# A relu mixture of experts: router's weights multiplied into the hidden rows, the experts summed in one PSUM bank

**Profiler page.** How to read it: one execution, slowest core, us unless ns; L and a number is a source line. 1 busy time by engine, 2 the same in 40 slices (tenths; PEclk the granted TensorE clock), 3 DMA queues, 4 the chain that set the end, 5 groups by cost and what they waited for, 6 DMA issues and landing times. The chain is left out here.

```text
span 1828.9 us, 37607 instructions
## 1 busy us (share of the span) xinstructions
PE 1480.1 (81%) x11614; PEld 1149.2 (63%) x11614; DVE 1300.8 (71%) x4152; ACT 975.6 (53%) x2017; POOL 855.7 (47%) x1432
## 2 busy tenths in 40 slices
PE   5999948966998998888885888888666999999830
PEld 3666638955777777555553555555466898888630
DVE  4999952267877776688875888888555688887522
ACT  2888835556343333577772877788433444444310
POOL 2456653375100000233325777898545555665426
PEclk9999978989899999699995999999878899999975
DMA  6777126611000000000000000000075000000043
GB/s 209 239 259 249 42 68 207 184 49 37 1 2 1 1 1 1 7 9 9 9 3 1 1 2 1 6 9 7 23 208 174 14 14 14 20 21 18 25 141 89
DMA packets 60977, 108.56 MB, mean 59 GB/s; under 512 B 11716, under 2 KB 49749, under 8 KB 59989
## 3 DMA queue, kind: packets, MB, share of 16 engines
q1 hardware_dynamic: 54644, 93.67, 16.3%
q0 software_dynamic: 6144, 12.60, 2.3%
HBM read 89.72 MB, written 52.17 MB: 78 GB/s over the span
## 5 line engine op out<-in xcount | busy, mean ns | idle before, releaser
L717 DVE TENSOR_REDUCE parts<-PS 128x8 fp32r<-128x1024 f32 x192 | 234.2, 1220 | 42.8 <-PE PS L463 38.7
L955 ACT ACTIVATE P<-PS 128x1024 f32<-128x1024 f32 x192 | 198.3, 1033 | 67.3 <-PE PS L478 67.2
L932 ACT CAST qS<-PS 32x512 fp32r<-32x512 f32 x384 | 220.9, 575 | 8.3 <-PE PS L430 4.9
L1799 DVE SCALAR_TENSOR_TENSOR X<-PS,wt,X 128x128 f32 (+1 forms) x480 | 134.5, 344 | 46.2 <-PE PS L1642 39.9
L1931 ACT ACTIVATE P<-PS,w_f_b 128x512 f32<-128x512 f32 x128 | 88.0, 687 | 143.1 <-PE PS L1623 141.3
L279 POOL TENSOR_TENSOR ve<-mv,eps_t 128x1 f32<-128x1 f32 x160 | 31.7, 198 | 265.2 <-DVE mv L275 262.5
L1642 PEld LDWEIGHTS PS<-w_f_w,P 128*128 128x128 f32 x1024 | 129.6, 192 | 39.9 <-issue 28.0
L1642 PE MATMUL PS<-w_f_w,P 128*128 128x128 f32 x1024 | 141.5, 282 | 13.8 <-DVE X L1799 12.0
L430 PE MATMUL PS<-ident_r,parts 128*128 128x128 f32 x768 | 126.7, 293 | 30.2 <-issue 25.8
L478 PE MATMUL PS<-qS,kS 128*128 128x512 f32 x384 | 147.2, 438 | 1.0 <-ACT P L955 0.8
L430 PEld LDWEIGHTS PS<-ident_r,parts 128*128 128x128 f32 x768 | 105.8, 201 | 54.4 <-issue 43.2
(11 more groups left out here) (303 smaller groups left out, 4283.7 us busy)
## 6 DMA issues: line engine op xcount, KB each, us to landing
P<-in_f_blob SPq DMA_DIRECT2D x12, 578.0 KB
Y<-in_f_blob SPq DMA_DIRECT2D x11, 578.0 KB
ctxT<-in_ctxT SPq DMA_DIRECT2D x128, 48.0 KB
tok<-hs SPq DMA_DIRECT2D x46, 128.0 KB, 3.1
hs<-yo SPq DMA_DIRECT2D x46, 128.0 KB, 4.0
P<-in_f_blob SPq DMA_DIRECT2D x12, 450.0 KB
Y<-in_f_blob SPq DMA_DIRECT2D x11, 450.0 KB
w_f_w<-in_f_w SPq DMA_DIRECT2D x2, 1024.0 KB, 5.6
```

What stands on the lines that cost most here:

```text
L717: e.tensor_reduce(parts[:, it.s, 0, 8 * half:8 * half + 8, 3, 0], S_ps[:, :, :].rearrange("p i (j t) -> p (i j) t", t=T), AXX, ALU.max)\
L932: m = e.copy(qS[r, it.s % 2, :, j, :], TP[0][r, :].rearrange("p (g t) -> p g t", g=4))
L955: e.activation(P[:, it.s % 2, 8 * half:8 * half + 8, :].rearrange("p h t -> p (h t)"), ST_ps[:, :, :].rearrange("p j n -> p (j n)"), ACT.E ...
L1799: m = e.scalar_tensor_tensor(out=X_s, in0=rows, scalar=wt[:, b, s, x:x + 1], in1=X_s, op0=ALU.mult, op1=ALU.add)
```

**Timings so far.**

| what | before |
|---|---|
| time, median of 3 runs | 1837.8 us (1833.06 to 1839.59) |
| span of the profiled execution | 1828.9 us |
| busy TensorE / VectorE / ScalarE / GpSimd | 81 / 71 / 53 / 47 % of the span |
| the mixture's stage, from the attention's last addition to the last addition | 453.6 to about 725.5 us |
| TensorE busy in the stage, 500 to 600 us | 91.19 us, granted clock 1.00 |
| VectorE / ScalarE / GpSimd busy in the same 100 us | 76.51 / 38.61 / 7.18 us |

**Reference program.**

```python
h = layernorm(x)                                   # 4096 rows of 128
p = softmax(h @ router_W + router_b)               # 15 experts
w = where(in_top3(logits), p, 0)                   # 12 of 15 weights are 0
y = relu(h @ sW1 + sb1) @ sW2 + sb2                # the shared expert, weight 1
for e in range(15):
    y += w[:, e:e+1] * (relu(h @ eW1[e] + eb1[e]) @ eW2[e] + eb2[e])
x = x + y
```

**Patch.** The stage is written anew as `mixture`. The second product now has the weights as the stationary operand, on fp32r high and low parts: three matmuls of 512 columns, and all 16 experts of a group accumulate in one PSUM bank. The router's weights must therefore be in the hidden rows before the product: they are turned, stored to DRAM, and read back by DMA as one row per expert spread over 128 partitions; VectorE multiplies. The weighted rows are rounded (ScalarE for even experts, VectorE for odd ones) and GpSimd subtracts for the low part. The sum of a group is copied, turned back and added to x once per group. Both weight matrices are loaded and split during the attention stage ahead, by ScalarE and GpSimd. The next masked attention clears `qS` with two memsets on GpSimd.

```diff
-                def y(g, b, x):
...
-                    for s in range(RING):
-                        for t in range(tiles):
...
-                            m = e.matmul(YP[(n_steps * b + x) % 2][:, s * T:(s + 1) * T], lhs, w2[:, x, t * D:(t + 1) * D],
-                                         start=(t == 0), stop=(t == tiles - 1))
-                def add(g, b, x):
...
-                    for s in range(RING):
...
-                            m = e.scalar_tensor_tensor(out=X_s, in0=rows, scalar=wt[:, b, s, x:x + 1], in1=X_s,
-                                                       op0=ALU.mult, op1=ALU.add)
+                def y(k):
+                    g, n = k // NX, order[k % NX]
+                    e.wait_ge(s_lo, at(s_lo, k + 1))
+                    e.matmul(SUM[g % 2], w2H[:, n, :], gH[k % 4], start=False, stop=False)
+                    e.matmul(SUM[g % 2], w2L[:, n, :], gH[k % 4], start=False, stop=False)
+                    e.matmul(SUM[g % 2], w2H[:, n, :], gL[k % 4], start=False, stop=(k % NX == NX - 1))\
+                     .then_inc(s_y, 1)
+            def high_rows(e, k):
...
+                if k % 2 == 0:
+                    e.copy(gH[k % 4], gW[k % 3]).then_inc(s_hiA, 1)
+                else:
+                    e.tensor_copy(gH[k % 4], gW[k % 3]).then_inc(s_hiV, 1)
+                def weigh(k):                      # VectorE
+                    q = weighted(k) - 1
+                    if k >= 3:
+                        e.wait_ge(s_lo, at(s_lo, k - 2))
+                    e.wait_ge(s_wB[q % 8], at(s_wB[q % 8], 16 * (q // 8 + 1)))
+                    e.wait_ge(s_relu, at(s_relu, k + 1))
+                    e.tensor_tensor(gW[k % 3], R[k % 2], wB[q % 8], ALU.mult).then_inc(s_gw, 1)
+                def low(k):                        # GpSimd
...
+                    e.tensor_tensor(gL[k % 4], gW[k % 3], gH[k % 4].bitcast(F32), ALU.subtract).then_inc(s_lo, 1)
+            def sync(e):
+                for g in range(GROUPS):
...
+                    e.dma_start(wd[g % 2], wT[0:NX, :]).then_inc(s_wd, 16)
+                    e.wait_ge(s_wd, at(s_wd, 16 * (g + 1)))
+                    for x in range(1, NX):
+                        q = (NX - 1) * g + x - 1
+                        if q >= 8:
+                            e.wait_ge(s_gw, at(s_gw, q - 7))
+                        e.dma_start(wB[q % 8], wd[g % 2][order[x]:order[x] + 1, :].broadcast_to([128, 512]))\
+                         .then_inc(s_wB[q % 8], 16)
+                def add(g):
+                    e.wait_ge(s_back, at(s_back, g + 1))
+                    e.tensor_tensor(X[:, g].rearrange("p s d -> p (s d)"), X[:, g].rearrange("p s d -> p (s d)"),
+                                    BT, ALU.add).then_inc(s_done, 1)
...
# in the attention stage ahead, eight times each
+            def a_mix(e, c):
+                raw, high, _ = mix_cut(c)
+                e.wait_ge(mix_loaded, 32)
+                e.copy(high, raw).then_inc(mix_high, 1)
+
+            def g_mix(e, c):
+                raw, high, low = mix_cut(c)
+                e.wait_ge(mix_high, c + 1)
+                e.tensor_tensor(low, raw, high.bitcast(F32), ALU.subtract).then_inc(mix_low, 1)
```

More of the change, by code:

```diff
@@ L105, in build @@
         jmask = sb("jmask", [D, 4])
+        parts = sb("parts", [T, RING, 2, H16, 4, DH], F32R)
         loads.append(("a0", ident[:], a["ident"]))
@@ L144, in build @@
         weight("f1", "f1_bg", [T, 15])
-        weight("f1", "f1_w1", [D, 16, 128])
         weight("f1", "f1_b1", [128, 16, 1])
-        weight("f1", "f1_w2", [128, 16, 128])
+        mix_raw = Y[:].rearrange("p g s d -> p (g s d)").rearrange("p (i x n) -> p i x n", i=2, n=128)
+        mix_loaded = sem("mix_weights")
+        mix_1 = parts[:].rearrange("p r a h c d -> p (r a h c d)").rearrange("p (i x n) -> p i x n", i=2, n=128)
+        mix_2 = sb("mix_2", [128, 2, 16, 128], F32R)
+        mix_high, mix_low = sem("w_high"), sem("w_low")
         weight("f1", "f1_b2", [16, D])
@@ L180, in build @@
         hs_last = nc.dram_tensor("hs_last", ((NREG - 1) * REG * BLK, D), F32).ap()
+        wd = nc.dram_tensor("wd", (2, 16, RING * T), F32).ap()
         zeroed, zeroed_last, bf_ready = sem("zeroed"), sem("zeroed_last"), sem("bf_ready")
@@ L207, in build @@
         qk = sb("qk", [T, 2, 2, H16, DH])
-        parts = sb("parts", [T, RING, 2, H16, 4, DH], F32R)
         vx = sb("vx", [T, RING, 4 * 136])
@@ L896, in pool @@
                     return
-                for item in unrolled(last if post else L + 3):
+                for t, item in enumerate(unrolled(last if post else L + 3)):
                     if it := item(0):
                         rsqrt(e, it)
+                    if masked and t < 2:
+                        e.memset(qS[:, t].bitcast(F32), 0.0).then_inc(s_pad, 1)
                     if projected and (it := item(1)):
@@ L926, in a_qS @@
             def a_qS(e, it):
+                if masked and it.n < 2:
+                    e.wait_ge(s_pad, at(s_pad, n_pad + it.n + 1))
                 if due(2 * (it.n - 1)):
@@ L1007, in attention16 @@
                    st=2 * B, exp=2 * B, av=B, rec=B, values_turned=B, values_normed=2 * B, o=B, out=B, done=B,
-                   pad=n_pad)
+                   pad=n_pad + (2 if masked else 0))
             if projected and not causal:
@@ L1041, in sync @@
             def sync(e):
+                before(e)
+                for i, name in enumerate(("f1_w1", "f1_w2")):
+                    e.dma_start(mix_raw[:, i], a[name]).then_inc(mix_loaded, 16)
                 for g in range(1, GROUPS):
@@ L1045, in sync, with cut_of, mix_cut @@
                         e.dma_start(ctxT[0:C, s, :], ctx_dram[:, g, s, :]).then_inc(s_ctx[s], 16)
+            CUTS = 8
+            def cut_of(t):
+                c = (t - 10) // 2
+                return c if (t - 10) % 2 == 0 and 0 <= c < CUTS else None
+            def mix_cut(c):
+                i, x = c // 4, slice(4 * (c % 4), 4 * (c % 4) + 4)
+                home = mix_1 if i == 0 else mix_2[:]
+                return mix_raw[:, i, x, :], home[:, 0, x, :], home[:, 1, x, :]
+            def a_mix(e, c):
[6 more added lines that the diff above has]
+                e.tensor_tensor(low, raw, high.bitcast(F32), ALU.subtract).then_inc(mix_low, 1)
             def tensor(e):
@@ L1151, in pool @@
                         rsqrt(e, Item(i // RING, i % RING))
+                        if cut_of(i) is not None:
+                            g_mix(e, cut_of(i))
                     return
@@ L1182, in scalar @@
                 e.wait_ge(sem(p + "weights"), 16 * n_loads[p[:2]])
-                for item in unrolled(4 + lead):
+                for t, item in enumerate(unrolled(4 + lead)):
+                    if cut_of(t) is not None:
+                        a_mix(e, cut_of(t))
                     if it := item(2 + lead):
@@ L2606, in routed, with mixture, own, weighted @@
                         combined=lambda n: at(s_comb, n), s_comb=s_comb)
+        def mixture(p, before):
+            E, TOP, NX, LAG = 15, 3, 16, 3
+            order = [E] + list(range(E))
+            K = GROUPS * NX
+            STATS, NORM, TURN, LOGITS, ROUTE, WTURN, BACK = 0, 1, 2, 4, 5, 12, LAG + 2
+            wg, b2, b1 = w[p + "wg"], w[p + "b2"], w[p + "b1"]
+            at = counted_from(dict(reached))
+            s_bn, s_st, s_ve, s_rs = (sem(n) for n in ("bn", "stats", "ve", "rstd"))
+            s_h, s_hps, s_hT, s_hH, s_hL = (sem(n) for n in ("h", "hps", "hT", "block_high", "block_low"))
+            s_lg, s_r, s_e, s_wt, s_sc = (sem(n) for n in ("logits", "route", "exp", "wt", "ms"))
+            s_wps, s_wT, s_wd = (sem(n) for n in ("wps", "wT", "weights_stored"))
+            s_wB = [sem(f"weights_spread{i}") for i in range(8)]
+            s_z, s_relu, s_gw = sem("z"), sem("g"), sem("weighted")
+            s_hiA, s_hiV, s_lo, s_y = sem("hi"), sem("qH"), sem("lo"), sem("y")
+            s_sum, s_back, s_done = sem("sum"), sem("turn"), sem("acc")
+            Z = [PS[:, bank, :] for bank in (0, 1, 2)]
+            SUM = [PS[:, 3, :], PS[:, 4, :]]
+            HP, LP, BT = PS[:, 5, :], PS[:, 6, :], PS[:, 7, :]
+            WP = HP
+            w1H, w1L, w2H, w2L = mix_1[:, 0], mix_1[:, 1], mix_2[:, 0], mix_2[:, 1]
+            P_f = P[:].rearrange("p b h t -> p (b h t)")
+            tok_f = tok[:].rearrange("p s h d -> p (s h d)")
+            G_f = G[:].rearrange("p s i d -> p (s i d)")
+            qS_f = qS[:].rearrange("p b g j t -> p (b g j t)")
+            in_P = [P_f[:, 512 * i:512 * i + 512] for i in range(8)]
+            R, gW = in_P[0:2], in_P[2:5]
+            wB = in_P[5:8] + [home[:, 512 * i:512 * i + 512] for home in (tok_f, G_f) for i in range(3)][0:5]
+            gH = [qS_f[:, 512 * i:512 * i + 512] for i in range(4)]
+            gL = [qS_f[:, 512 * i:512 * i + 512] for i in range(4, 8)]
+            hH, hL = (buf[:].rearrange("p b j t -> p b (j t)") for buf in (kx, kS))
+            sumT = sg[:]
```

(292 more changed lines are left out.)

385 lines of the change are left out of this document (removed).

**Outcome.** New time over old: 1.053, so slower.

The changed kernel takes 1932.1 us (1928.27 to 1934.07), the kernel before 1835.4 us in the same runs: 97 us more, a ratio of 1.053 (95% interval 1.0505 to 1.0554). The forecast was 1902 us, 64 more than before, in a range of 1845 to 1950.

The account below looks back on a forecast made before the run. TensorE bounded the mixture before; afterwards VectorE and GpSimd work adds up to 40 us per group, 320 for eight against 264. That 56 plus 19 outside gives 75 us, shaded to 1902 us, range 1845 to 1950.

Parts of the forecast that it names:

- The lock: Mixture loop: VectorE's two-input SBUF operations and GpSimd's do not seem to run side by side, so their times add up.
- TensorE would need about 1.5 us per expert: Mixture's second product: three rounded matmuls, about 0.75 us, replace the float32 product of 1.1 us per expert.
- Multiply, half a rounding and low part: Mixture loop, VectorE and GpSimd: 0.62 + 0.2 to 0.3 + 1.28, about 2.1 us per expert, 34 us per group.
- Router, statistics and the group's own low part: Small router steps, GpSimd's row statistics and the group's low part wait on the same thing: an estimated 6 us more per group.
- The sum: Whole kernel: 56 us in the loop plus 19 outside, 75 us more, shaded a little for overlapping ends to 1902 us.
- Terms outside the loop: About 8 us before the first multiply, some 8 us GpSimd work in the attention stage ahead, 3 us for memsets.
- The stage ahead: Attention stage before the mixture: some 8 us of extra GpSimd work.
- Head and tail of the mixture: About 8 us added, as the first multiply waits for router, store and spread.
- The two memsets: Outside the loop: 3 us added.
- the other side: Engines overlap, TensorE or GpSimd paces at 1.6 us per expert, stage falls 50 us against 19 added: 1805 us; faster 0.12.

Follow-up runs that it names:

- the four other versions: Changed kernel with places in order moved, 1910.3 us; roundings off VectorE, 1911.6; that plus multiply reading PSUM, 1886.3; all of these, 1878.3.
- both edits together: Changed kernel with places in the order moved, all roundings on ScalarE and the multiply reading relu from PSUM: 1878.3 us, ratio 1.0231.

**Why the prediction was right, and which terms were off.**

**The main cause.** The change takes work off TensorE and puts it on two engines that cannot do it side by side. A VectorE operation with both inputs in SBUF, or a fast VectorE cast from SBUF, and a GpSimd subtraction exclude each other for all but some 0.15 us, where the timelines let that be read; this is the sharing spoken of below. With the multiply's input taken from PSUM and the casts given to ScalarE, and only the waits on the buffers fitted to that, the time fell from 1932.1 to 1886.3 us: 46 of the 97 us lost. In that run the longest multiply fell from 1.81 to 0.695 us and the median subtraction from 1.38 to 1.29 us. The casts alone, given to ScalarE, brought 20.5 us, in part because VectorE simply has less to do; the other 25 us came with the multiply's input in PSUM, at the same 0.69 us per multiply, and are the cleaner measure of the sharing. Of the 51 us left, some 34 lie in the preparing of the seven next groups, 13.4 us each against 8.5 before, and most of the rest outside the loop, as told below.

**The lock, read before the change: right.** The prediction took it from one 128-wide addition on VectorE that lasted 1.63 us and ended just after a GpSimd operation under way. It called that operation a subtraction; it is a multiply, 1024 wide, which changes nothing in the reading. After the change a 0.43 us cast lasted a median of 1.38 us, and a 0.22 us router step 1.29 us. The Trainium skill says so too, in "SBUF — State Buffer", section "SBUF: two separate sides": the pair of ports that VectorE shares with GpSimd is "an exclusive lock", held by whichever starts first for its whole instruction, between a GpSimd operation and VectorE operations in a two-port mode, or with two SBUF inputs where GpSimd reads SBUF too. The traces here agree but for the 0.15 us: a subtraction that began 0.63 us before a multiply's end took 1.76 us and not 1.28 + 0.63.

**TensorE would need about 1.5 us per expert: right.** With the sharing removed the last group ran at 1.55 us per expert, and single steps at 1.40. So the smaller matmul work did arrive; before, the last group ran at 1.59. But a gain of some 0.2 us per expert was all there was in the loop itself. The prediction took the second product's busy time, 1.1 us per expert, for its cost; by the start times in the last group before it was 0.81 of the 1.59, and the three new matmuls take 0.70. The 2.0 to 2.1 us per expert of the other groups came from the preparing of the next group, which the change does not take away.

**Multiply, half a rounding and low part, 34 us per group in a row: too much.** The last group, where they stand almost alone, took 1.83 us per expert, 29 us per 16. The three terms at their unhindered lengths make 2.1 to 2.2, so the exclusive stretch is somewhat shorter than the instruction in the records.

**Router, statistics and the group's own low part, an estimated 6 us per group: the term that was mis-sized most.** It measured 14.4 us per group (43.7 less 29.3), where the kernel before paid 8.5. The prediction named the waits of the small router steps and of the row statistics for the shared ports. It left out three things. GpSimd's row statistics now stand, in its program order, behind up to three subtractions, so VectorE waits (3.7 us in a middle group) before it can normalise the next group, and TensorE, in its order, 2.5 to 3.5 us with it. The router's weights must now be turned before the next group starts, for they go into the rows ahead of the second product, and TensorE waits another 2.8 to 3.7 us for them. And after each hold TensorE runs at 0.50 of its clock for some microseconds: 1.4 us per expert become 2.56. These are not the sharing seen from another side: with the large operations' sharing removed the two waits were still 3 us each in every group, and the preparing still took 13.4 us (38.2 less 24.8). With the next group's work moved two experts later alone, 22 of the 97 us came back; with that on top of the removed sharing only 8 more. The two errors, 5 us too much and 8 too little per group, partly cancelled: 40 us were forecast per group, 43.7 measured.

**The sum.** Its terms gave 56 us in the loop and 19 outside, 75 in all; measured were some 72 and 24. From 1837.8 us that is 1913, and the prediction took 11 us off because ends of operations may overlap. They do, by 5 us per group, but more was missing elsewhere. That 1932 us still lies in the range owes something to the two errors of opposite sign, which is luck.

**Terms outside the loop: 19 us forecast, about 24 measured.** The stage ahead ends 12.1 us later where 8 were forecast. Of these, 7.7 us lie between its first and last addition to x (69.5 to 77.2 us), which has eight 1.25 us subtractions on GpSimd; 4.4 us lie before the first of them, where the new 2 MB of weights load and the first gathered rows are used 4.8 us later. In the four other versions, with the same code up to there, that first addition began 2.9 to 6.6 us later than before, so this part is uncertain by some 2 us. Head and tail of the mixture took 10.8 us more against 8. The two memsets cost 1.4 us and not 3: from the mixture's last addition to the first turned row it was 3.4 us before and 4.8 after. TensorE's wait at the head is for the router (6.45 us before it turns the weights). The store and the spread, which the forecast named too, do not show as a wait: the first multiply starts 7.8 us after the first product, behind a normalisation that waited 6.4 us for GpSimd. These are differences between two traces; no run tried them alone.

**What stays open.** With both edits together the kernel stood at 1878.3 us, 43 above the kernel before. Its trace, set against the one before (48 us apart), has 12 us more ahead of the mixture, 9 more at its head and tail, 20 more in the seven groups, none in the eighth, and 6 to 7 behind the mixture, where the versions with the same code there differ by as much among themselves. So an expert by itself no longer costs more than before, and the preparing of the next group does: 11.4 us per group against 8.5. How that divides between the router's small steps, which still share, the holds and the half clock behind them was not isolated. The move by two experts shifted the router and the turn of its weights together, so a larger distance between the two is untried, and that a placement exists which beats the kernel before was not shown.

**Why the other side did not happen.** A pace of 1.6 us per expert on engines that overlap was forecast to give 1805 us. Even with the large operations no longer sharing, 1.55 us per expert was reached only in the last group. Between groups the pace is set by who waits for whom.

**What to carry to other kernels.**

Before giving a TensorE-bound stage more elementwise work, add up VectorE's two-input and fast operations on SBUF and GpSimd's operations as if they were one engine, and do not forget the small ones: each of them can wait for a whole large one (1.29 us instead of 0.22). A multiply with one input left in PSUM took the same 0.69 us and kept out of GpSimd's way. If a weight moves from behind a product to ahead of it, what computes the weight moves onto the path too. Look where TensorE's program order will be held for it, and count the half clock after the hold.

**What the runs showed of the hardware.**

A GpSimd memset held up a VectorE operation with one tensor input, though it reads nothing. In the changed kernel the first normalisation of the next attention stage, 0.35 us before, lasted 1.73 us and ended with the memset of `qS`:

```profile
825.44 1.81 POOL L905 MEMSET qS<- 128x2048 f32 x1
825.60 1.73 DVE L292 TENSOR_SCALAR h<-X,mv,rstd 128x128 f32<-128x128 f32 x1 [0.91 <-POOL rstd L285]
```

In the kernel before:

```profile
730.53 0.35 DVE L288 TENSOR_SCALAR h<-X,mv,rstd 128x128 f32<-128x128 f32 x1 [0.91 <-POOL rstd L281]
```

This is one instance. The Trainium skill, "SBUF — State Buffer", section "Who interferes with whom", has operations with two SBUF inputs spared by a GpSimd instruction that merely writes, but not those that run in a two-port mode, which a `tensor_scalar` can. The row agrees with that.

The 30 MB that the spreading adds hardly held up the multiply: over the 120 multiplies VectorE's idle time ended on ScalarE's relu (57.3 us), and none of it was put down to a transfer (in the two versions with the places in the order moved, one wait of 5.4 and one of 5.8 us was), though the DMA engines moved 88 GB/s between 500 and 600 us where they moved 1 before.
